# A graph and expert network on one core: attention's one-hot numbers and message weights in PSUM, and its combine stage written out with three groups in flight

## What was changed

In the attention stage, the row of node numbers is copied once into PSUM, and the compare that makes the one-hot matrices reads it there. The message weights are computed twice by the same small operation, once into the message tile as before (for ScalarE and for the sum of weights) and once into PSUM, where the large multiply of VectorE reads them.

The combine stage is a function of its own now, written out for the seven groups. Both normalisations are applied by ScalarE (a scale and a shift for each tile), VectorE computes the moments, scale and shift. The slot rows and slot numbers have three sets of buffers. Each engine's order interleaves the groups: VectorE ranks and places group g-1 after the sums and moments of group g and the first moments of group g+1. ScalarE copies two turned tiles in one instruction. A table of gates that nothing read is gone.

```diff
         fe = [c.ps(ctx, f"fe{h}", [P, HK, 3, 2 * H]) for h in range(2)]
         factor = [c.sb(ctx, f"factor{h}", [P, HK, 2 * H]) for h in range(2)]
         accp = c.ps(ctx, "accp", [P, 512])
+        nodes = c.ps(ctx, "nodes", [P, P])
+        weight = c.ps(ctx, "weight", [P, 2, HK, H])
         gathered = [[g] for g in c.gathered]
...
                 dve.memset(c.acc[:, :, :], 0.0).then_inc(final_step, 1)
+                dve.tensor_copy(nodes[:, :], c.iota[:, :]).then_inc(nodes_ready, 1)
 
                 dve.sem_inc(rows_free, NR)
                 dve.wait_ge(final_step, after(1))
+                dve.wait_ge(nodes_ready, after(1))
 
...
-                                dve.tensor_tensor(oh[u % 2][h][:, :, :], spread(c.iota[:, :].unsqueeze(1), [P, HK, P]),
+                                dve.tensor_tensor(oh[u % 2][h][:, :, :], spread(nodes[:, :].unsqueeze(1), [P, HK, P]),
                                                   spread(dl[u % 2][:, h * HK:(h + 1) * HK].unsqueeze(2), [P, HK, P]),
                                                   ALU.is_equal).then_inc(onehot_ready, 1)
...
                                 dve.tensor_tensor(msg[h][:, :, :, HD], pair[h][:, :, 0, :], pair[h][:, :, 1, :], ALU.max).then_inc(w_ready, 1)
-                                dve.wait_ge(w_ready, after(6 * t + 3 * h + 3))
+                                dve.tensor_tensor(weight[:, h, :, :], pair[h][:, :, 0, :], pair[h][:, :, 1, :], ALU.max).then_inc(w_ready, 1)
+                                dve.wait_ge(w_ready, after(8 * t + 4 * h + 4))
                                 dve.tensor_tensor(msg[h][:, 0:KV, :, 0:HD],
                                                   rows[u][:, h * HK:h * HK + KV, 0:D].rearrange("p k (h d) -> p k h d", h=H),
-                                                  spread(msg[h][:, 0:KV, :, HD:], [P, KV, H, HD]), ALU.mult).then_inc(msg_ready, 1)
+                                                  spread(weight[:, h, 0:KV, :].unsqueeze(3), [P, KV, H, HD]), ALU.mult).then_inc(msg_ready, 1)
...
-def combine(c, gate, gate_b, xt_all=None, slot_rows=None):
...
+def combine(c, gate, gate_b, slot_rows):
...
+        mv = [c.sb(ctx, f"mv{n}", [P, G, 2]) for n in range(2)]
+        sd = [c.sb(ctx, f"sd{n}", [P, G]) for n in range(2)]
+        rstd = [c.sb(ctx, f"rstd{n}", [P, G]) for n in range(2)]
+        shift = [c.sb(ctx, f"shift{n}", [P, G]) for n in range(2)]
...
+        slotted = [[c.sb(ctx, f"slotted{n}{m}", [P, G, z.R]) for m in range(2)] for n in range(3)]
...
+        to = [c.sb(ctx, f"to{n}", [P, G, 2], I32) for n in range(3)]
...
+        tp = [c.ps(ctx, f"tp{i}", [P, 2, KC * P]) for i in range(2)]
+        lgp = [c.ps(ctx, f"lgp{n}", [P, G, X]) for n in range(2)]
...
+            for g in range(NG + 1):
+                if g < NG:
+                    turn(g)
+                if g > 0:
+                    count_before(g - 1)
+                if g < NG:
+                    route(g)
...
+            def first_norm(g):
+                act.wait_ge(added, after(g))
+                act.wait_ge(slotted_free, after(max(g - 2, 0)))
+                act.wait_ge(scale_ready, after(nth(g, 0)))
+                for j in range(G):
+                    act.activation(slotted[g % 3][1][:, j, 0:D], row(g, j), ACT.Identity, scale=rstd[0][:, j:j + 1], bias=shift[0][:, j:j + 1]).then_inc(xn_ready, 1)
+
+            def second_norm(g):
+                act.wait_ge(slotted_free, after(max(g - 2, 0)))
+                act.wait_ge(scale_ready, after(nth(g, 1)))
+                for j in range(G):
+                    act.activation(slotted[g % 3][0][:, j, 0:D], row(g, j), ACT.Identity,
+                                   scale=rstd[1][:, j:j + 1], bias=shift[1][:, j:j + 1]).then_inc(xm_ready, 1)
...
+                for p, tiles in enumerate(pairs):
+                    act.wait_ge(turned, after(g * NP + p + 1))
+                    act.activation(xt[:, tiles[0]:tiles[-1] + 1, :, :].rearrange("p t k n -> p t (k n)"),
+                                   tp[p % 2][:, 0:len(tiles), :], ACT.Copy).then_inc(xt_ready, 1)
...
+            deviate(0, 0)
+            first_norm(0)
+            for g in range(NG + 1):
+                if g < NG:
+                    deviate(g, 1)
+                if g > 0:
+                    raise_e(g - 1)
+                if g < NG:
+                    second_norm(g)
+                if g + 1 < NG:
+                    deviate(g + 1, 0)
+                if g < NG:
+                    turn(g)
+                if g + 1 < NG:
+                    first_norm(g + 1)
+                if g < NG:
...
+            for g in range(NG):
+
+                pool.wait_ge(to_ready, after(g + 1))
+                pool.wait_ge(copied, after(g + 1))
+                for j in range(G):
+                    for m in range(2):
+                        pool.indirect_dma_start(slot_rows, bass.IndirectOffsetOnAxis(ap=to[g % 3][:, j, m:m + 1], axis=0),
+                                                slotted[g % 3][m][:, j, :], None).then_inc(scattered, 16)
+                pool.wait_ge(scattered, (g + 1) * (G * 2 * 16))
+                pool.sem_inc(slotted_free, 1)
...
+            def scale(g, n):
+                dve.wait_ge(sd_ready, after(nth(g, n)))
+                ch.link(dve.reciprocal(rstd[n][:, :], sd[n][:, :]))
+                dve.wait_ge(var_ready, after(nth(g, n)))
+                dve.scalar_tensor_tensor(shift[n][:, :], mv[n][:, :, 0], -1.0, rstd[n][:, :], ALU.mult, ALU.mult).then_inc(scale_ready, 1)
+
+            def add(g):
+                dve.wait_ge(xn_ready, after((g + 1) * G))
+                group = c.res[:, g * G:(g + 1) * G, :]
+                ch.link(dve.tensor_tensor(group, group, slotted[g % 3][1][:, :, 0:D], ALU.add))
+                mine = group.rearrange("p t (h d) -> p t h d", h=H)
+                att = c.acc[:, g * G:(g + 1) * G, :].rearrange("p t (h d) -> p t h d", h=H)[:, :, :, 0:HD]
+                dve.tensor_tensor(mine, mine, att, ALU.add).then_inc(added, 1)
+                dve.wait_ge(added, after(g + 1))
...
+                dve.wait_ge(slotted_free, after(max(g - 2, 0)))
+                for m in range(2):
+                    last = dve.tensor_reduce(slotted[g % 3][m][:, :, D + 1], part[:, :, m, :], AX.X, ALU.add)
+                    dve.tensor_scalar(slotted[g % 3][m][:, :, D], c.node[:, g * G:(g + 1) * G], float(m * z.T * P), None, ALU.add)
...
+            for g in range(NG + 1):
+                if g < NG:
+                    add(g)
+                    moments(g, 1)
+                if g > 0:
+                    lower(g - 1)
+                if g < NG:
+                    scale(g, 1)
+                if g + 1 < NG:
+                    moments(g + 1, 0)
+                if g > 0:
+                    choose(g - 1)
+                if g + 1 < NG:
+                    scale(g + 1, 0)
+                if g > 0:
+                    place(g - 1)
+            ch.link(dve.tensor_tensor(count[:, :], filled[:, :], c.home[:, :], ALU.subtract))
...
-        c.gates = c.sb(ctx, "gates", [P, z.T, z.X])
```

More of the change, by code:

```diff
@@ L680, in attend_bounded @@
         accp = c.ps(ctx, "accp", [P, 512])
+        nodes = c.ps(ctx, "nodes", [P, P])
+        weight = c.ps(ctx, "weight", [P, 2, HK, H])
         gathered = [[g] for g in c.gathered]
         names = ("idx_ready", "rows_free", "ab_ready", "dve_step", "onehot_ready", "turned", "oht_ready", "fe_ready",
-                 "w_ready", "msg_ready", "last_msg_ready", "main_done", "acc_added", "final_step")
+                 "w_ready", "msg_ready", "last_msg_ready", "main_done", "acc_added", "final_step", "nodes_ready")
         (idx_ready, rows_free, ab_ready, dve_step, onehot_ready, turned, oht_ready, fe_ready,
-         w_ready, msg_ready, last_msg_ready, main_done, acc_added, final_step) = (s(n) for n in names)
+         w_ready, msg_ready, last_msg_ready, main_done, acc_added, final_step, nodes_ready) = (s(n) for n in names)
         run_st = s("run_st")
@@ L1072, in _ @@
                 weigh(c, fin, dve)
-def combine(c, gate, gate_b, xt_all=None, slot_rows=None):
-    conv = xt_all is not None
+def combine(c, gate, gate_b, slot_rows):
     nc, z = c.nc, c.z
-    G, KC, D, X, H, HD, A, W = z.G, z.KC, z.D, z.X, z.H, z.HD, z.A, z.W
-    NN = 1 if conv else 2
-    c.phase = "combine_sums" if conv else "combine_attention"
+    G, KC, D, X, H, HD, A, W, NG = z.G, z.KC, z.D, z.X, z.H, z.HD, z.A, z.W, z.NG
+    pairs = [range(j, min(j + 2, G)) for j in range(0, G, 2)]
+    NP = len(pairs)
+    c.phase = "combine_attention"
     with ExitStack() as ctx:
@@ new lines, in combine @@
+        pad = c.sb(ctx, "pad", [P, z.U, z.R])
+        chosen = c.sb(ctx, "chosen", [P, G, 2, X])
+        part = c.sb(ctx, "part", [P, G, 2, X])
+        either = c.sb(ctx, "either", [P, G, X], BF16)
+        slot = c.sb(ctx, "slot", [P, G, X])
+        to = [c.sb(ctx, f"to{n}", [P, G, 2], I32) for n in range(3)]
+        to_f = c.sb(ctx, "to_f", [P, G, 2])
```

(167 more changed lines are left out.)

41 lines of the change are left out of this document (3 added, 38 removed).

## The computation

```python
# first layer, attention: 4 heads of 64
e = leaky_relu((s_src + p_src)[src] + (s_dst + p_dst)[dst], 0.2)
a = exp(e - segment_max(e, dst)[dst]); a = a / segment_sum(a, dst)[dst]
out = segment_sum(ft[src] * a, dst)
x = x + (out + layernorm(x))
# gate of the first layer's experts
probs = softmax(layernorm(x) @ gate_w + gate_b); top2 = top_k(probs, 2)
x = x + sum(top2 weights * experts(layernorm(x)))
# second layer: segment_sum of messages, relu, and dense experts
```

## Baseline

| what | value |
|---|---|
| median of 3 runs | 5678.0 us (5677.68 to 5680.81) |
| profiled execution, its own time | 5690.3 us |
| span of the profile | 5688.5 us |
| busy: TensorE | 3982.9 us (70%) |
| busy: GpSimd | 3641.5 us (64%) |
| busy: VectorE | 2294.8 us (40%) |
| busy: ScalarE | 1584.5 us (28%) |
| attention's last work on VectorE | starts 2442.63 us, lasts 13.22 us |
| combine, first and last instruction | 2465.37 us, 2796.16 us |
| first transfer of the expert stage after it | 2813.97 us |

### One profiled run, no edit

The page is one execution under the profiler, slowest core; times in us unless marked ns, Lnnn a source line. Parts: engine busy times, 40 slices in busy tenths (PEclk is TensorE's granted clock), DMA queues, the critical chain, the costliest instruction groups (busy, mean ns, idle before and its releaser), DMA issues. The chain is left out here.

```text
span 5688.5 us, 86724 instructions
## 1 busy us (share of the span) xinstructions
PE 3982.9 (70%) x17950; PEld 2660.2 (47%) x17951; DVE 2294.8 (40%) x5497; ACT 1584.5 (28%) x4088; POOL 3641.5 (64%) x3577
## 2 busy tenths in 40 slices
PE   3466666666677776622299754999998888876867
PEld 2344445455555555521166542555555444443534
DVE  3444555555556666654222241333323222222311
ACT  1233334444444444411133240222221111111112
POOL 0277777777777777613222227777777777777774
PEclk9677888888888889955599887999999999997988
DMA  2233333333333333301323375555555555555553
GB/s 85 64 100 100 99 99 98 95 96 98 96 96 94 95 95 95 86 20 43 90 89 95 97 260 157 159 157 155 162 161 160 159 160 155 159 161 157 160 159 108
DMA packets 372928, 678.71 MB, mean 119 GB/s; under 512 B 157982, under 2 KB 225677, under 8 KB 372711
## 3 DMA queue, kind: packets, MB, share of 16 engines
q0 software_dynamic: 201152, 594.94, 37.5%
q1 hardware_dynamic: 136046, 50.25, 3.6%
q10 hardware_dynamic: 35641, 32.63, 1.8%
HBM read 616.23 MB, written 62.24 MB: 119 GB/s over the span
## 5 line engine op out<-in xcount | busy, mean ns | idle before, releaser
L567 POOL DMA_INDIRECT attend_bounded_rows<-rows_attention,attend_bounded_idx x1568 | 1689.9, 1078 | 710.5 <-issue 484.4
L1770 POOL DMA_INDIRECT sums_and_experts_rows<-rows_sums,sums_and_experts_idx x1760 | 1720.8, 978 | 600.0 <-issue 564.3
L785 PE MATMUL attend_bounded_accp<-attend_bounded_msg,attend_bounded_oh 128*128 128x260 f32 x3904 | 1195.0, 473 | 331.4 <-DVE attend_bounded_msg L844 331.4
L785 PEld LDWEIGHTS attend_bounded_accp<-attend_bounded_msg,attend_bounded_oh 128*128 128x128 f32 x3904 | 917.4, 241 | 533.5 <-issue 348.4
L1819 PE MATMUL sums_and_experts_accp<-sums_and_experts_rows,sums_and_experts_oh 128*128 x1752 | 669.8, 421 | 415.8 <-SPq L1786 335.4
L1958 ACT ACTIVATE sums_and_experts_hid<-sums_and_experts_up,all_aff 128x512 f32<-128x512 f32 (+1 forms) x416 | 311.2, 752 | 1063.2 <-PE sums_and_experts_up L1860 561.6
L744 ACT ACTIVATE attend_bounded_msg<-attend_bounded_rows,attend_bounded_msg 128x64 f32<-128x64 f32 x1952 | 519.2, 337 | 272.6 <-DVE attend_bounded_msg L842 270.5
L1820 PE MATMUL sums_and_experts_accp<-sums_and_experts_rows,sums_and_experts_oh 128*128 x1752 | 521.3, 298 | 0.0
L1819 PEld LDWEIGHTS sums_and_experts_accp<-sums_and_experts_rows,sums_and_experts_oh 128*128 x1752 | 182.2, 104 | 712.7 <-issue 582.0
L844 DVE TENSOR_TENSOR attend_bounded_msg<-attend_bounded_rows,attend_bounded_msg 128x768 f32<-128x768 f32 x488 | 467.7, 958 | 16.9
L739 ACT ACTIVATE attend_bounded_oht<-attend_bounded_tp 128x512 bf16<-128x512 bf16 x488 | 276.0, 591 | 495.7 <-PE attend_bounded_tp L767 490.8
(11 more groups left out here) (259 smaller groups left out, 3821.6 us busy)
## 6 DMA issues: line engine op xcount, KB each, us to landing
sums_and_experts_rows<-rows_sums,sums_and_experts_idx POOLq DMA_INDIRECT x1760
attend_bounded_rows<-rows_attention,attend_bounded_idx POOLq DMA_INDIRECT x1568
experts_gelu_rows<-slot_rows SPq DMA_DIRECT2D x28, 516.0 KB, 3.8
collect_y<-results POOLq DMA_DIRECT2D x14, 896.0 KB, 8.0
rows_sums<-collect_thirds SPq DMA_DIRECT2D x7, 1344.0 KB, 5.2
src_runs<-src_units SPq DMA_DIRECT2D x438, 2.0 KB
sums_and_experts_own<-turned_rows ACTq DMA_DIRECT2D x53, 128.0 KB, 2.8
rows_attention<-project_rows SPq DMA_DIRECT2D x7, 910.0 KB, 4.3
```

Of the source, the lines that this page charges most:

```text
L567: pool.indirect_dma_start(rows[u][:, k, :], None, tab, bass.IndirectOffsetOnAxis(ap=idx[u][:, k:k + 1], axis=0)).then_inc(gathered[u][k * ...
L785: last = pe.matmul(accp[:, 0:H * A], oh[u % 2][h][:, k, :], msg[h][:, k, :, :].rearrange("p h a -> p (h a)"), start=(h == 0 and k == 0), s ...
L1770: pool.indirect_dma_start(rows[k][:, u, :], None, tab, bass.IndirectOffsetOnAxis(ap=idx[:, u, k:k + 1], axis=0)).then_inc(gathered[u], 16)
```

## On the chip

Run time went down by 3.8%.

The changed kernel takes 5460.4 us (median, 5454.9 to 5466.9), against 5678.2 us before: a ratio of 0.9616 with a 95% interval of 0.9599 to 0.9633, 218 us less.

A forecast was written before the change was run, and what follows sets the result against it. Attention was taken as bounded by GpSimd's issue of gathers for most of its length. Savings of 93 us there and 132 us in the combine stage gave 5678 - 225 = 5453 us, 8 times in 10 between 5390 and 5525.

The forecast's parts named there:

- The hold on the gathers: Attention: with a PSUM operand in both large VectorE operations, 1,568 gathers fall to about 0.945 us, 208 us less on GpSimd.
- How much of it arrives: Attention: work behind the gathers takes over before the middle of the stage, so an estimated 93 us is saved.
- The added small operation: Attention: one more small VectorE operation, an estimated 0.25 us for each pair of batch and block on the chain.
- The combine stage: Combine: with three groups in flight scatters nearly touch; six gaps of 26.4 us keep 4.4 us each, 132 us saved.
- The slower reading from PSUM: Attention: VectorE reads PSUM half again as slowly, about 1.9 us more per pair, costing 240 us: 5790 us.

## Afterwards

### Why the prediction was right, and which terms were off

The gain has two causes. Attention: GpSimd's gathers are no longer held by VectorE's two large operations, so their mean fell from 1,078 to 946 ns; with this part of the change alone the kernel took 5602.5 us, about 80 us less than before. Combine: GpSimd's scatters overlap the other engines' work on later groups, so their period fell from 45.8 to 22.5 us; from there the written-out combine takes the kernel to 5460.4 us, another 142 us. The two hardly touch each other: with attention's part alone the combine stage began at 2391.4 us, with both at 2386.6 us, and in a run with the new combine and attention's operands in SBUF (half of the summing matmuls left out) the scatters started 22.9 us apart.

- **The hold on the gathers.** The forecast read from the trace that a gather is held when it starts within an operation of VectorE with two SBUF operands, and not when one operand is in PSUM, and gave 208 us less on GpSimd. The trace after shows 206 us (1689.9 to 1483.7 us busy), and a gather that starts 0.35 us into the multiply takes 0.95 us. One reading was inexact: a held gather was said to last until VectorE's operation is over, but the one of 1.40 us, which started 0.37 us into a multiply of 0.96 us, ends 0.81 us after it, so the hold costs the overlap less some 0.14 us. The sum used measured durations and does not depend on this. The Trainium skill, "SBUF — State Buffer", section "Who interferes with whom", states that a VectorE instruction with two SBUF inputs contends with a GpSimd instruction that reads SBUF, and that one with at most one SBUF input, outside the two-port modes, does not. The trace agrees: an indirect gather, whose indices lie in SBUF, took 1.40 us when it started within the first kind and 0.95 us within the second.
- **How much of it arrives.** The forecast let the work behind the gathers take over before the middle of the stage and kept 93 of the 208 us. The place held: ScalarE, the first to need the rows, waits for gathers to land until shortly before 1000 us, when 613 of 1,568 have been issued, and from there to 2300 us never. In the kernel before it waited only 16.4 us for landings from 1500 to 2300 us, so in that part little was to be won by shorter gathers. GpSimd itself keeps 80 gathers in 100 us without a break up to about 1300 us, as it runs ahead into free buffers; by then 852 are out. The combine stage began 79 us earlier, so this term was 14 us too large. From 1500 us on the pace is 74 gathers, at the end 67 in 100 us, set by the chain of VectorE, ScalarE and the sums. That this chain keeps the rest is shown: with shorter messages and the same gathers and matmuls, GpSimd issued 81 in 100 us up to 2100 us, and the combine began at 2248.0 us in place of 2386.6 us. With half of the summing matmuls left out instead, it began only 28 us earlier: the granted clock of a stretch fell from 0.90 to 0.62, and the matmuls that were left kept TensorE busy for 904.1 us where all of them had for 1152.9 us. How the chain's share divides between VectorE and ScalarE is open.
- **The added small operation.** The forecast gave it 0.25 us for each pair of batch and block. It does not depend on the operation before it, starts 0.09 us after it and overlaps it: the multiply starts 0.30 us after the weights' operation (2356.16 to 2356.46 us) where it was 0.22 to 0.23 us, so about 0.08 us for each half on VectorE, 0.15 us for the pair.
- **The combine stage.** The forecast took 22 us from each of six gaps, 132 us. The mean period fell by 23.3 us (45.8 to 22.5), 140 us in six, as the gaps shrank from 26.5 to 3.1 us where the forecast left 4.4 us; the first scatter came 4.4 us later after the stage's start (43.8 for 39.4 us) and the way from the last scatter to the expert stage was 5.9 us shorter, together 141 us. That the overlap makes most of it is shown by a run with two sets of slot rows: with the normalising on ScalarE and the loop written out kept and only the third set gone, five of six periods were 40 to 41.5 us, the kernel took 5556.3 us, and 93 of the 141 us were lost. So those two without the third set are not enough; whether three sets would do without them no run shows.
- **The slower reading from PSUM**, named as the strongest way to a slower time (VectorE reading PSUM half again as slowly), did not come: the multiply took 954 ns for 958, the compare 687 for 692.

The errors of the two terms, 14 us too much and 9 us too little, nearly cancel in the total of 5453 against 5460.4 us: that the total came closer than either term is luck.

### What to carry to other kernels

Where GpSimd's issue of indirect transfers sets the pace, look in the timeline for transfers that last longer when they start within an operation of VectorE, and count the excess over the shortest: that sum is what a PSUM operand can take off GpSimd. Then ask what the next engine in the chain takes for the same batch, since only the difference arrives; here it was 79 of 206 us. In a loop of stages with a scatter, count the buffer sets that let the scatter of one group run under the work of the next two, and try one set fewer to see what the overlap is worth.

### What the runs showed of the hardware that was not expected

Leaving out half of attention's summing matmuls took only a fifth off the time that TensorE was busy with them, 1152.9 to 904.1 us: the granted clock of the stretch from 1500 to 1600 us went from 0.90 to 0.62, and a row of eight took 3.80 us at a clock of 0.50 where a row of 16 took 3.75 us at 1.00. The Trainium skill, "TensorE: Matmul & The Clock Gate", section 'Part 1: The HAM clock gate (the "warmup" mystery)', states that the array's clock has a level of 1.2 GHz and one of 2.4 GHz and follows TensorE's recent activity; the runs agree with both, with 0.50 and 1.00 in these two rows and the lower mean where there were fewer matmuls. To take TensorE off a chain by leaving matmuls out, the clock of the stretch has to be read beside the count.
